# Two norms and a band attention between an expert layer and local attention, run by chunks of 512 tokens

### What is the reference?

```python
# x: (2048, 128); sa, ca, ga, sb, cb, gb: the modulation of block 1, one value per channel
x = x + gb0 * experts(h0)                        # block 0 ends: product-key experts, 8 heads, top 16
h = layernorm(x) * (1 + ca) + sa                 # "norm 2" of the kernel
q, k, v = split(h @ W_qkv + b_qkv, 3)            # one head of 128
s = (q @ k.T) / sqrt(128 * 32) * band            # band: key j of query i only if 0 <= i - j < 32
a = layernorm(s @ v) * ln_w + ln_b               # "norm 3"; no softmax
x = x + ga * a
z = layernorm(x) * (1 + cb) + sb                 # "norm 4"
for l in range(2):                               # local attention, 8 heads of 64, window 64,
    z = local_attention_layer(z, l)              # rotary, softmax, then a gated MLP
out = x + gb * z
```

### What was edited?

The three norms and the band attention become one pipeline over four chunks of 512 tokens, written out in the fixed order of each engine's program; its first steps stand inside the last expert tile, and its last ones inside the start of local attention's first layer. The normalised deviations are written where they are used, with no scale and shift for norms 2 and 3: the scale (1 + ca) goes into the projection weights and the shift into their biases, the factor of the scores into the query's weights, the mean of each row is taken from the value weights and their bias, so that the context comes out centred and norm 3 needs no centring matmul, and the shift of norm 3 is added to XT on GpSimd. Projections, scores and the product with the band now work on 512 or 2 x 160 columns at once. The last expert tile's hidden weights are formed by VectorE straight from the accumulator banks, where ScalarE copied and GpSimd multiplied them before.

```diff
-        wqkv1_s = sb("wqkv1_s", [P, 3 * D])
-        bv_b = sb("bv_b", [P, D])
+        wqkv1_s = sb("wqkv1_s", [P, 4 * D])
+        bv_b = wqkv1_s[:, 3 * D:4 * D]
...
+        mid_dev = {2: bank(7), 3: bank(3), 4: bank(6)}
+        mid_sq = {2: sq_s[:, 0, :], 3: sq_s[:, 1, :], 4: h2[:, 0, :]}
+        mid_std = {2: rstd[:, 0, :], 3: rstd[:, 1, :], 4: h2[:, 1, :]}
+
+        def mid_var(n, c):
+            return bank(2) if n == 3 else bank(5) if (n, c) == (2, 0) else bank(0)
...
-            hidden_weights(NT - 1, 1)
+
+            def add_bias(c):
+                pool.wait_ge(cen_of[2], START + c + 1)
+                xt = XT[:, c * CH:(c + 1) * CH]
+                nc.gpsimd.tensor_tensor(xt, xt, gl[:, 1:2].to_broadcast([P, CH]), ALU.add).then_inc(xb_ready, 1)
+
+            pool.wait_ge(shift_ready, START + 1)
+            add_bias(0)
+            add_bias(1)
...
+            def mid_squares(n, c):
+                act.wait_ge(cen_of[n], START + c + 1)
+                act.wait_ge(var_of[n], START + c)
+                A.activation(mid_sq[n], mid_dev[n], ACT.Square).then_inc(sq_of[n], 1)
+
+            def mid_inv_std(n, c):
+                act.wait_ge(var_of[n], START + c + 1)
+                act.wait_ge(nrm_of[n], START + c)
+                A.activation(mid_std[n], mid_var(n, c), ACT.Ln, bias=eps_c[:, 0:1]).then_inc(ln_of[n], 1)
+                act.wait_ge(ln_of[n], START + c + 1)
+                A.activation(mid_std[n], mid_std[n], ACT.Exp, scale=-0.5).then_inc(std_of[n], 1)
+
+            def bias_q(c):
+                act.wait_ge(q1_ps, START + c + 1)
+                A.activation(q1[:, c % 2, :], bank(1), ACT.Identity, bias=bqk[:, 0:1]).then_inc(q1_ready, 1)
+
+            def scaled_z(c):
+                act.wait_ge(nrm_of[4], START + c + 1)
+                A.activation(chunk_of(ZA, c, 1), mid_dev[4], ACT.Identity, scale=mod[:, 10:11],
+                             bias=mod[:, 9:10]).then_inc(zin_ready, 1)
...
+                if left == 0:
+                    exp_and_ln()
                 if left >= 2:
                     copy_xn(t + 2, u, off + 2 * TILE)
                 copy_pairs(t, 0)
@@ -706,54 +756,18 @@
                 copy_pairs(t, 1)
                 if left >= 1:
                     copy_simT(t + 1, 1 - u)
+                if left == 0:
+                    mid_squares(2, 0)
                 if lead >= 1:
                     copy_weights(t - 1)
                 copy_pairs(t, 2)
+                if left == 0:
+                    mid_inv_std(2, 0)
                 if left >= 1:
                     gelu(t + 1, 1 - u)
                 copy_pairs(t, 3)
...
-            norm(2, lambda c: chunk_of(HT, c), mod[:, 7:8], mod[:, 6:7], between=first_columns)
...
+                if l == 0:
+
+                    mid_squares(2, 1)
+                    bias_q(0)
+                    mid_inv_std(2, 1)
+                    mid_squares(3, 0)
+                    mid_inv_std(3, 0)
+
+                    bias_q(1)
+                    mid_squares(2, 2)
+                    mid_squares(4, 0)
+                    mid_inv_std(2, 2)
+                    mid_squares(3, 1)
+                    mid_inv_std(4, 0)
+                    mid_inv_std(3, 1)
+                    scaled_z(0)
...
+            mm(bank(5)[:, 0:1], wqkv1_s[:, 0:D], mod[:, 6:7])
+            mm(bank(5)[:, 1:2], wqkv1_s[:, D:2 * D], mod[:, 6:7])
+            mm(bank(5)[:, P:P + D], hc[:, 0, :], wqkv1_s[:, 2 * D:3 * D]).then_inc(shift_ps, 1)
...
+            def mid_deviations(n, c):
+                if n == 2:
+                    pe.wait_ge(x2_done, START + CT * (c + 1))
+                    pe.wait_ge(nrm_of[2], START + c)
+                else:
+                    pe.wait_ge(x3_done, START + c + 1)
+                    pe.wait_ge(zin_ready, START + c)
+                mm(mid_dev[n], center[:, :], chunk_of(XT, c)).then_inc(cen_of[n], 1)
+
+            def mid_means(n, c):
+                pe.wait_ge(sq_of[n], START + c + 1)
+                if n == 3:
+                    pe.wait_ge(score_ready, START + 2 * c + 2)
+                elif n == 4 or c >= 2:
+                    pe.wait_ge(ln_of[2], START + (min(c + 3, NC) if n == 4 else c))
+                    pe.wait_ge(ln_of[4], START + (c if n == 4 else c - 2))
+                mm(mid_var(n, c), mean[:, :], mid_sq[n]).then_inc(var_of[n], 1)
...
+            def project_q(c):
+                pe.wait_ge(nrm_of[2], START + c + 1)
+                if c == 0:
+                    pe.wait_ge(kept_ready, START + EH * NT - 1)
+                pe.wait_ge(score_ready, START + 2 * c)
+                mm(bank(1), wqkv1_s[:, 0:D], chunk_of(HT, c)).then_inc(q1_ps, 1)
+
+            def project_k(c):
+                if c == 0:
+                    pe.wait_ge(kept_ready, START + EH * NT)
+                pe.wait_ge(ln_of[3], START + c)
+                mm(bank(2), wqkv1_s[:, D:2 * D], chunk_of(HT, c)).then_inc(k1_ps, 1)
+
+            def project_values(c):
+                pe.wait_ge(q1_ready, START + c + 1)
+                for j in range(CT):
+                    o = c * CH + j * TILE
+                    ins = mm(bank(1)[:, j * D:(j + 1) * D], HT[:, o:o + TILE], wqkv1_s[:, 2 * D:3 * D])
+                ins.then_inc(v1_ps, 1)
+
+            def band_scores(c):
+                u = c % 2
+                pe.wait_ge(q1_ready, START + c + 1)
+                pe.wait_ge(k1_ready, START + c + 1)
+                for j in range(CT):
+                    if j == 2:
+                        pe.wait_ge(v1_ready, START + c + 1)
+                    o, own = bank(2 - j // 2)[:, (j % 2) * (TILE + SPAN):], j * TILE
+                    ins = mm(o[:, 0:TILE], k1[:, u, own:own + TILE], q1[:, u, own:own + TILE])
+                    if c or j:
+                        w = k1[:, u, own - TILE:own] if j else k1[:, 1 - u, CH - TILE:CH]
+                        ins = mm(o[:, TILE:TILE + SPAN], w, q1[:, u, own:own + SPAN])
+                    if j % 2:
+                        ins.then_inc(score_ps, 1)
+
+            def band_values(c):
+                u = c % 2
+                pe.wait_ge(v1_ready, START + c + 1)
+                pe.wait_ge(x3_done, START + c)
+                for j in range(CT):
+                    if j % 2 == 0:
+                        pe.wait_ge(score_ready, START + 2 * c + j // 2 + 1)
+                    o = bank(3)[:, j * TILE:(j + 1) * TILE]
+                    ins = mm(o, v1[:, u, j, :], sc[:, u, j, 0:TILE])
+                    if c or j:
+                        w = v1[:, u, j - 1, :] if j else v1[:, 1 - u, CT - 1, :]
+                        ins = add(o[:, 0:SPAN], w, sc[:, u, j, TILE:TILE + SPAN])
+                ins.then_inc(cen_of[3], 1)
+
+            pe.wait_ge(ln_of[2], START + 1)
             turn_quad(NT - 1, 1, 0)
+            mid_deviations(2, 1)
+            project_q(0)
+            project_k(0)
+            project_values(0)
+            mid_means(2, 1)
+            band_scores(0)
+            band_values(0)
             turn_quad(NT - 1, 1, 1)
-            experts_out(NT - 1, False, 7)
-
-
-            mean_squares(2, range(0, 2))
-            pe.wait_ge(x2_done, START + NT)
-            deviations(2, range(2, 4), lambda c: chunk_of(XT, c))
-            mean_squares(2, range(2, 4))
+            mid_means(3, 0)
+
+            project_q(1)
+            project_k(1)
+            project_values(1)
+            experts_out(NT - 1, False, True)
+            mid_deviations(2, 2)
+            band_scores(1)
+            mid_deviations(4, 0)
+            mid_means(2, 2)
+            band_values(1)
+            mid_means(4, 0)
+            mid_means(3, 1)
...
+                    project_q(2)
+                    project_k(2)
+                    project_values(2)
+                    mid_deviations(2, 3)
+                    band_scores(2)
+                    mid_deviations(4, 1)
+                    project_qk(base, 0)
+                    mid_means(2, 3)
+                    band_values(2)
+                    mid_means(4, 1)
+                    mid_means(3, 2)
+
+                    project_q(3)
+                    project_k(3)
+                    project_values(3)
+                    band_scores(3)
+                    mid_deviations(4, 2)
+                    project_qk(base + 1, 1)
+                    band_values(3)
+                    mid_means(4, 2)
+                    mid_means(3, 3)
+
+                    pe.wait_ge(nrm_of[2], START + NC)
+                    turn_qk(base, (1,))
+                    mid_deviations(4, 3)
+                    turn_qk(base, (0,))
+                    mid_means(4, 3)
...
+            wv = wqkv1_s[:, 2 * D:4 * D].rearrange("p (a d) -> p a d", a=2)
+            V.tensor_copy(hc[:, 0, :], mod[:, 6:7].to_broadcast([P, TILE]))
+            V.tensor_scalar(gl[:, :], cols[:, CLW:CLW + 2], mod[:, 8:9], None, ALU.mult)
+            step(V.tensor_reduce(vmean[:, :], wv, AX_X, ALU.add))
```

(195 more changed lines are left out.)

149 lines of the change are left out of this document (65 added, 84 removed).

### Where does the old version spend its time?

One profiled execution on the slowest core, in us unless ns is written; L12 is line 12 of the kernel. 1 busy time (PEld: TensorE's weight loads), 2 busy tenths in 40 slices (PEclk: granted clock), 3 DMA queues, 4 the chain that ended last, 5 costly groups with the idle time before them and its releaser, 6 DMA issues.

```text
span 996.7 us, 17642 instructions
## 1 busy us (share of the span) xinstructions
PE 822.9 (83%) x5004; PEld 530.4 (53%) x5004; DVE 755.4 (76%) x2830; ACT 600.3 (60%) x1515; POOL 486.2 (49%) x375
## 2 busy tenths in 40 slices
PE   5667778787787877767868999998986999999987
PEld 3524455555554545446625666666433766666633
DVE  1938899999999999722258999998236899999523
ACT  3665545455554555426576788777634777877652
POOL 4003677767777776853024555553034455555100
PEclk9677999999999999987998999999988999999989
DMA  6600000000000000000000000000000000000001
GB/s 216 186 0 0 1 2 1 0 1 0 0 0 0 0 0 0 1 1 0 1 0 1 1 0 0 0 0 1 0 1 0 2 0 0 0 0 1 1 1 42
DMA packets 17692, 11.55 MB, mean 12 GB/s; under 512 B 6083, under 2 KB 16749, under 8 KB 17517
## 3 DMA queue, kind: packets, MB, share of 16 engines
q1 hardware_dynamic: 15932, 11.02, 3.5%
q10 hardware_dynamic: 1712, 0.01, 0.1%
HBM read 9.98 MB, written 1.05 MB: 11 GB/s over the span
## 4 chain that ended last, share of the span: by engine, by line
PE 37%; DVE 25%; ACT 20%; issue 14%; POOL 1%; DVEq 1%; DMA 1%; SPq 0%; ACTq 0%; POOLq 0%
PE PS L915 26%; DVE arena L1497 12%; ACT arena L821 8%; PE PS L1195 4%; ACT arena L684 4%; PE PS L919 4%; DVE nmx L1623 3%; DVE arena L1591 2%; PE PS L1162 2%; DVE cand L1479 2%; ACT arena L834 1%; ACT rstd L577 1%; DVE PS L1483 1%; ACT rstd L580 1%; DVE arena L1593 1%
## 5 line engine op out<-in xcount | busy, mean ns | idle before, releaser
L684 ACT COPY arena<-PS 128x512 f32<-128x512 f32 x256 | 131.8, 599 | 143.3 <-PE PS L915 143.3
L438 POOL TENSOR_TENSOR arena<-arena 128x1024 f32<-128x1024 f32 x64 | 151.0, 2359 | 113.1 <-DVE arena L1497 113.1
L915 PE MATMUL PS<-ZA,ZB 64*128 64x512 f32 x512 | 132.9, 635 | 80.1 <-DVE arena L1497 54.6
L1497 DVE SCALAR_TENSOR_TENSOR arena<-PS,thr,arena 128x1024 f32<-128x1024 f32 x128 | 158.5, 1279 | 26.5 <-ACT arena L684 23.7
L821 ACT ACTIVATE arena<-PS,nmx 128x192 f32<-128x192 f32 x256 | 103.7, 431 | 35.0 <-DVE nmx L1623 35.0
L915 PEld LDWEIGHTS PS<-ZA,ZB 64*128 64x128 f32 x512 | 51.1, 192 | 121.4 <-issue 121.4
L495 POOL TENSOR_TENSOR arena<-arena 128x512 f32<-128x512 f32 x64 | 64.6, 1010 | 100.2 <-ACT arena L798 97.4
L501 POOL TENSOR_TENSOR arena<-arena,rr 128x512 f32<-128x512 f32 x32 | 52.4, 1638 | 87.7 <-ACT rr L811 87.7
L438 POOL TENSOR_TENSOR rotL<-arena 128x1024 f32<-128x1024 f32 x32 | 75.4, 2357 | 2.8
L915 PE MATMUL PS<-wqkv_s,hc 128*128 128x512 f32 (+1 forms) x160 | 67.7, 536 | 8.5 <-ACT arena L798 3.2
L1640 DVE TENSOR_SCALAR arena<-arena,rinv 128x192 f32<-128x192 f32 x256 | 68.0, 329 | 1.1
(11 more groups left out here) (205 smaller groups left out, 1938.8 us busy)
## 6 DMA issues: line engine op xcount, KB each, us to landing
rot_s<-in_rotary SPq DMA_DIRECT2D x1, 2048.0 KB
wqkv_s<-in_L_ffn_wqkv SPq DMA_DIRECT2D x1, 1536.0 KB
x_tok<-in_L_attn_x SPq DMA_DIRECT2D x4, 256.0 KB, 4.3
rotL<-in_L_ffn_wq SPq DMA_DIRECT2D x1, 1024.0 KB, 7.6
out<-x_tok SPq DMA_DIRECT2D x4, 256.0 KB, 2.3
wmod_s<-in_L_wmod SPq DMA_DIRECT2D x2, 384.0 KB, 5.5
w_s<-in_L_ffn_w SPq DMA_DIRECT2D x1, 682.0 KB
arena<-in_L_ffn_expert_down SPq DMA_DIRECT2D x1, 512.0 KB, 9.4
```

The source lines that it names most:

```text
L438: nc.gpsimd.tensor_tensor(out, a, b, ALU.add).then_inc(added_ready, 1)
L684: A.copy(head_s[2 * p + j][:, n * CH:(n + 1) * CH], bank(2 * j + n)).then_inc(pair_ready, 1)
L915: return nc.tensor.matmul(o, w, m, start=start, stop=stop)
L1497: V.scalar_tensor_tensor(out=head_s[h], in0=PS[:, 2 * j * CH:2 * (j + 1) * CH], scalar=thr[:, u, h:h + 1], in1=head_s[h], op0=ALU.is_ge, o ...
```

### How long did it take before?

| | |
|---|---|
| median of 3 runs | 995.97 us (993.62 to 997.11) |
| the profiled execution | 998.5 us, span 996.7 us |
| TensorE matmuls busy | 822.9 us (83%) |
| VectorE busy | 755.4 us (76%) |
| ScalarE busy | 600.3 us (60%) |
| GpSimd busy | 486.2 us (49%) |
| TensorE clock granted, mean | 0.948 of full speed |

### Faster or slower?

Faster: a run takes 2.5% less time than it did.

The changed kernel takes 970.56 us (969.65 to 971.36, 4 runs) where the kernel before takes 995.66 us on the same chip: a ratio of 0.9749, 95% interval 0.973 to 0.9769. That is 25.1 us less. The profiled execution took 970.73 us, its span is 969.0 us.

A forecast was written before the change was run, and what follows sets the result against it. With nothing saturated before, TensorE's work was to set the pace: 49 us of matmuls plus 10 us of waits from about 430 us, maxima 32 us earlier, about 30 us left after added costs: 966 us, range 954 to 979 us.

The forecast's parts named there:

- the mechanism: From expert stage's end to local attention's first maxima: four chunks in flight at different steps, so TensorE's own work sets the pace.
- the sum: From about 430 us, TensorE's matmuls plus waits give 489 us; first maxima of local attention near 493 instead of 525 us.
- 49 us of matmuls: TensorE in the pipeline: 40 us for four chunks, about 9 us for last tile's turns, experts and local attention's first projections.
- 10 us of waits inside the segments: Chain inside each chunk's stretch of the pipeline (projection, bias, scores, band, context): 2.5 us added for each.
- 4 us behind them to the maxima: After 489 us the last chunk's norms partly hang over, putting local attention's first maxima near 493 us.
- The step that missed: TensorE's pipeline matmuls: a full-width one takes 3.81 / 4 = 0.95 us, seven per chunk 6.7 us.
- Costs that were expected and hardly came: Expert stage: a norm in its tail about 1 us; centring and scaling weights with three matmuls ahead of it 1 to 2 us.
- The way to the other side: Fixed VectorE and ScalarE queues make segments wait for the older chunk, some 22 us each: 999 us; chance of slower 0.02.

### Why was the prediction right, and where its sum missed?

The forecast was 966 us with a range of 954 to 979 us, faster; 970.56 us was measured. The direction holds, and so does the mechanism in the main: chunks in flight at different steps, TensorE busy most of the time, its waits filled. One term of the sum was left out, and others were off in ways that partly cancel.

**Main cause: waits filled with other work.** The kernel before ran the last expert tile, norm 2, the band attention, norm 3 and norm 4 one after the other; from its last comparison in the expert stage (429.72 us) to local attention's first maxima (525.25 us) it needed 95.53 us, with TensorE busy for 64.8 of the 85 us from 440 to 525 us. The changed kernel needs 69.34 us, and TensorE is busy 24.72 of the first 25 us. With the changed kernel's instructions put in order chunk after chunk, local attention last, the kernel took 1012.83 us, 42 us more and 1.6% more than the kernel before. With the old order kept and the eight passes of scale and shift that folding spares left out, it took 992.13 us beside 997.02 us. So without the overlap there is no gain, and these spared passes are worth some 5 us.

**Less work for TensorE has a share that no run separates.** Over the stage TensorE's idle time fell by 13.4 us (23.3 to 9.9 us), and its busy time by 12.8 us (72.2 to 59.4 us) at a mean clock of 0.91 before and 0.90 after. An estimate from these figures: with the old 72.2 us of matmuls and the new 9.9 us of idle time the stage would be 82 us, and half of its 26.2 us would be lost. Norm 3 without its four centring matmuls and matmuls over 512 columns in place of 128 account for some of this work; neither was tried alone, and the overlap was not tried with the old work. What is shown is that the overlap is needed, not that it would do alone.

**Which overlap pays.** With nothing of the stage begun before the last expert tile ended, the kernel took 985.62 us: 15.1 of the 25.1 us lie there (12.2 us when each kernel is taken as a ratio to the runs of the kernel before beside it), where VectorE in the kernel before waits 13.72 us for the last tile's result. With nothing of local attention begun before the stage ended it took 973.35 us, so that overlap is worth only 2.8 us net, or 1.5 us by the ratios, whose intervals overlap. The prices do not add up to the whole: in both kernels the stretches of low clock moved too.

**TensorE's work was sized well, the waits less so.** The prediction had 49 us of matmuls, 10 us of waits inside the segments (2.5 us for each chunk's stretch), and 4 us behind them to the maxima: 63 us from 430 us. With TensorE's gaps filled, when the clock is full, TensorE is busy 60.2 us from 430 to 492.6 us, of which 8.2 us are filling: 52 us, of which some 2.4 us are the masks and scores of local attention, which the sum left out. The changed kernel's idle stretches between 430 and 498 us sum to 9.8 us, but they lie elsewhere than forecast: none of note with the first two chunks, 5.8 us at the projections of the third and fourth (2.91 + 2.37 and two below 0.3), and 4.0 us behind them (2.89 + 0.25 + 0.83). So the waits inside the segments were put 4 us too high, and by luck that hid part of the term that was missing.

**The step that missed: every matmul was priced at the full clock.** The sum took 0.95 us for each of 512 columns throughout and put the first maxima at 493 us; they came at 498.93 us, 5.9 us late. TensorE is busy 58.9 us from 430 to 498.8 us in the changed kernel, where the same work takes 52 us at full clock: 7 us more. After gaps of 2.91 and 2.37 us, in which TensorE waited for a bias that stood behind local attention's copies and squares in ScalarE's queue, the granted clock was 0.57 (457 to 465 us) and 0.51 (478 to 485 us), near the lower of the two levels, 1.2 GHz. Useless matmuls put into TensorE's gaps held it at 1.00 and shortened the stage by 5.8 us to 63.58 us, with 8.2 us of work added, and the kernel took 965.83 us. This is the missing term.

**Costs that were expected and hardly came.** They were put at 2 to 3 us in all; that they did not come made up for some of the 5.9 us. The norm inside the last expert tile was priced at 1 us: the last comparison started at 429.59 us, 0.13 us earlier than before. Folding the modulation into the weights was priced at 1 to 2 us: the first comparison of the expert stage came 1.35 us later (84.88 against 83.53 us), but at the last tile's first comparison (412.39 against 412.42 us) nothing of it was left. By which wait the expert stage made that up was not tried.

**The way to the other side** was that queues in fixed order make each segment wait for the older chunk's chain, 22 us a segment, 999 us in all. It showed in small. From the key's bias of the third chunk to that of the fourth the changed kernel took 19.8 us, against 10.5 and 13.2 us for the two stretches before; with the query's bias moved ahead of the older chunk's scaling and the copies it took 14.4 us, with only TensorE's gaps filled 17.2 us, and with nothing of local attention in it 12.1 us. So the order of the queue, the clock behind the gap and local attention's own work each have a part in it.

### What carries over to other kernels?

When a stage is a chain of waits over all engines, look first at its start: independent work that can start inside the tail of the stage before was worth 12 to 15 of 25 us here, the overlap at the other end only some 3 us or less. Place the short operation that TensorE waits for ahead of the copies for later stages in its engine's queue: with the query's bias first the kernel took 964.71 us instead of 970.56 us, though only 1.95 us of it show inside the stage, as other waits and another stretch of low clock took the place of the first. And price matmuls behind an idle gap at the granted clock of such a stretch, not at that of a busy one.

### What did the runs show of the hardware?

Work that nobody needs made the kernel faster, 965.83 instead of 970.56 us. Three groups of matmuls in gaps of 2.4 to 2.9 us kept the granted clock at 1.00, and the stage shrank from 69.34 to 63.58 us; without them the same 16 matmuls of scores took 1.87 us in one segment and 3.40 us in another. The page "TensorE: Matmul & The Clock Gate" of the Trainium skill, section "What's actually happening", says that a gate in front of the array sets its rate to half or full by how busy it has been lately. The trace agrees: 1.00 in the filled stretches, 0.57 and 0.51 behind the gaps.

Not every gap was followed by a fall. In the changed kernel the gap of 2.89 us before 492.82 us left the clock at 1.00 up to 500 us. With the query's bias moved first in ScalarE's order, which shifts everything behind it by some 8 us, a gap of the same 2.89 us was followed by 0.52 over 10 us. Which gap costs is thus not read from its length alone.
